# GpSimd background work by slot, VectorE order, and renewal of keys and values in a two-layer cross attention

**Trace summary.** One profiled execution on the slowest core, in us unless ns is written; L12 is line 12 of the kernel. 1 busy time (PEld: TensorE's weight loads), 2 busy tenths in 40 slices (PEclk: granted clock), 3 DMA queues, 4 the chain that ended last, 5 costly groups with the idle time before them and its releaser, 6 DMA issues.

```text
span 1216.4 us, 26715 instructions
## 1 busy us (share of the span) xinstructions
PE 1080.3 (89%) x8720; PEld 852.8 (70%) x8720; DVE 896.7 (74%) x1860; ACT 728.5 (60%) x1119; POOL 731.5 (60%) x977
## 2 busy tenths in 40 slices
PE   5876889999989998999989998999999999999876
PEld 4765667777767776777767876777777777777654
DVE  5854777786768777787867777787768868777865
ACT  3444666565666665566656656666655656666552
POOL 3214355666758575766747666675746667675855
PEclk9977999999999999999999999999999999999998
DMA  7547375666756575676646566475566656565533
GB/s 271 159 127 145 95 155 113 152 138 128 161 93 150 117 151 125 128 161 110 165 81 162 121 147 138 105 172 108 139 110 153 137 128 161 103 147 112 126 81 91
DMA packets 389155, 163.19 MB, mean 134 GB/s; under 512 B 354413, under 2 KB 354925, under 8 KB 389025
## 3 DMA queue, kind: packets, MB, share of 16 engines
q1 hardware_dynamic: 389025, 161.49, 59.3%
HBM read 39.42 MB, written 21.32 MB: 50 GB/s over the span
## 4 chain that ended last, share of the span: by engine, by line
PE 57%; issue 11%; ACT 11%; DVE 8%; POOL 6%; DMA 3%; SPq 2%; ACTq 1%; POOLq 0%; DVEq 0%
PE misc L644 23%; PE misc L755 11%; PE scores L775 11%; PE heads_out L791 8%; PE misc L741 4%; ACT k_now L920 3%; DVE prob L1144 2%; POOL zc L556 2%; ACT prob L931 2%; ACT xT L897 2%; DMA probT<-part 2%; ACT part L930 1%; ACT zc L904 1%; POOL part L567 1%; POOL rstd L503 1%
## 5 line engine op out<-in xcount | busy, mean ns | idle before, releaser
L567 POOL TENSOR_TENSOR part<-prob,part 128x616 f16<-128x616 f32 x256 | 348.3, 1363 | 377.1 <-ACT prob L931 371.6
L644 PE MATMUL misc<-xT,w_q 128*128 128x512 f32 x1536 | 406.2, 411 | 3.9 <-DVE xT L1116 3.9
L644 PEld LDWEIGHTS misc<-xT,w_q 128*128 128x128 f32 x1536 | 286.0, 193 | 64.3 <-DVE xT L1116 4.7
L930 ACT ACTIVATE part<-prob 128x616 f16<-128x616 f32 x256 | 182.7, 714 | 201.7 <-DVE prob L1144 141.5
L775 PE MATMUL scores<-k_now,q_all 128*128 128x308 f16 x1536 | 258.6, 307 | 14.9 <-DVE prob L1144 14.9
L791 PEld LDWEIGHTS heads_out<-v_now,probT 128*128 128x128 f16 x3840 | 163.1, 100 | 149.0 <-issue 63.3
L791 PE MATMUL heads_out<-v_now,probT 128*128 128x66 f16 (+1 forms) x3840 | 193.0, 204 | 83.9 <-DVE zc L1162 36.4
L1144 DVE TENSOR_TENSOR prob<-scores,top 128x616 f32<-128x616 f32 x256 | 203.5, 795 | 14.6 <-POOL part L567 6.8
L1136 DVE TENSOR_REDUCE top<-scores 128x8 f32<-128x616 f32 x256 | 199.7, 780 | 15.0 <-issue 13.4
L755 PE MATMUL misc<-w_o,cT 128*128 128x512 f32 x768 | 210.6, 415 | 0.1
L895 ACT ACTIVATE q_all<-misc,cols 128x512 f16<-128x512 f32 x128 | 87.9, 687 | 170.2 <-PE misc L644 169.8
(11 more groups left out here) (90 smaller groups left out, 1013.2 us busy)
## 6 DMA issues: line engine op xcount, KB each, us to landing
xnew<-x SPq DMA_DIRECT2D x64, 256.0 KB, 2.9
xin<-xnew SPq DMA_DIRECT2D x64, 256.0 KB, 2.5
result<-zc SPq DMA_DIRECT2D x64, 256.0 KB, 2.5
v_now<-value_images SPq DMA_DIRECT2D x32, 396.0 KB, 3.7
probT<-part SPq DMA_TRANSPOSE x512, 2.6
value_images<-v_now SPq DMA_DIRECT2D x2, 1584.0 KB, 7.9
x<-w_turned SPq DMA_DIRECT2D x3, 1024.0 KB, 6.6
x<-wk SPq DMA_DIRECT2D x1, 1024.0 KB, 9.2
```

What stands on the lines that cost most here:

```text
L567: pool.tensor_tensor(parts[LO][u % 2][:, 0:UK], prob[u % 2], parts[HI][u % 2][:, 0:UK], ALU.subtract).then_inc(s_plow, 1)
L644: mm = pe.matmul(dst, w[a][:, k, g * P:(g + 1) * P], act[b][:, k, :], start=(n == 0), stop=(n == 3 * KC - 1))
L930: act.activation(parts[HI][u % 2][:, 0:UK], p, ACT.Exp).then_inc(s_phigh, 1)
```

**Old kernel.**

| what | value |
|---|---|
| time, median of 3 | 1218.48 us |
| profiled execution: its own time / its span | 1218.26 / 1216.4 us |
| TensorE matmul busy | 1080.3 us (89%) |
| VectorE, ScalarE, GpSimd busy | 896.7, 728.5, 731.5 us |
| mean granted TensorE clock | 0.951 |
| chain that ended last: TensorE / issue / ScalarE / VectorE / GpSimd | 57 / 11 / 11 / 8 / 6% |
| of it the key copies (k_now L920) / the last scale (zc L556) | 3% / 2% |
| key copies | 128 of 718 ns on ScalarE, 91.9 us |
| value renewals | 32 of 396 KB |

**Computes.**

```
layer 0: y = x  + softmax(q k^T / sqrt(32)) v      q from layernorm(x), k and v from layernorm(ctx)
layer 1: z = y  + softmax(q k^T / sqrt(32)) v Wo + bo      q from y, k and v from ctx
result    = layernorm(z) * gamma + beta
```

**Change tried.** Keys: the four ScalarE copies per layer and block are replaced by four DMA copies per layer and batch, and the values also are renewed once per batch. VectorE: the reciprocal of the denominators goes ahead of the second low part, and the normalisation of the heads ahead of the statistics. GpSimd, and with it the statistics on VectorE, the last norm on ScalarE and the stores: other slots. The diff, without the parts that only count semaphores or serve the last rounds:

```diff
+            def renew_keys(layer, b):
+
+                if not exists(b) or b % PER_BATCH:
+                    return
+                if b == 0:
+                    sp.wait_ge(s_clear, 7)
+                    sp.wait_ge(s_klow, 2 * KC)
+                else:
+                    sp.wait_ge(s_scores, unit(layer, b - 1, UNITS - 1))
+                for part in range(GH):
+                    r = slice(part * HD, (part + 1) * HD)
+                    sp.dma_start(k_now[layer][r, :, :, part * C:(part + 1) * C], k_all[layer][r, b // PER_BATCH])\
+                      .then_inc(s_k[layer], 16)
+
             def renew_values(layer, b):
 
-                if not exists(b):
-                    return
-                n = b // PER_BATCH
-                if isinstance(b, int) and b == 0:
+                if not exists(b) or b % PER_BATCH:
+                    return
+                if b == 0:
                     sp.wait_ge(s_place, 16 * len(places) * 2)
                 else:
                     sp.wait_ge(s_pv, unit(layer, b - 1, UNITS - 1))
-                src = v_images[layer]
-                sp.dma_start(v_now[layer][:], src[:, n]).then_inc(s_v[layer], 16)
+                sp.dma_start(v_now[layer][:], v_images[layer][:, b // PER_BATCH]).then_inc(s_v[layer], 16)
...
                         if at == (0, 2):
+                            renew_keys(1, m - 1)
+                        elif at == (0, 3):
                             store(m - 2, 0)
-                        elif at == (0, 3):
                             renew_values(1, m - 1)
...
                         elif at == (1, 0):
                             keep(m + 1, 2)
+                            if m >= 0:
+                                renew_keys(0, m + 1)
...
-                            renew_values(0, m + 1)
-                            if not late:
+                            if m >= 0:
+                                renew_values(0, m + 1)
...
                         if at == (0, 1):
-                            finish(m - 2, 0)
                             if steady:
                                 x_columns(m + 1, 2)
+                        elif at == (0, 2):
+                            finish(m - 2, 0)
                         elif at == (0, 3):
                             if steady:
                                 x_columns(m + 1, 3)
@@ -599,26 +621,30 @@
                             last_columns(m - 2, 1)
                         elif at == (0, 5):
                             add_x(m, 1, odd)
+                        elif at == (0, 6):
                             finish(m - 2, 1)
                         elif at == (0, 7):
+                            if not late:
+                                last_columns(m - 2, 2)
                             add_x(m, 2, odd)
                         elif at == (1, 0) and not late:
-                            last_columns(m - 2, 2)
+                            finish(m - 2, 2)
                         elif at == (1, 1):
                             last_columns(m - 2, 2 if late else 3)
                             add_x(m, 3, odd)
-                        elif at == (1, 2):
+                        elif at == (1, 2) and late:
+                            last_columns(m - 2, 3)
+                        elif at == (1, 3):
                             if late:
-                                last_columns(m - 2, 3)
-                            else:
                                 finish(m - 2, 2)
-                            if not is_int(m, -1):
+                            elif not is_int(m, -1):
                                 x_columns(m + 2, 0)
-                        elif at == (1, 3):
-                            finish(m - 2, 2 if late else 3)
-                            if not is_int(m, -1):
+                        elif at == (1, 4):
+                            if late:
+                                finish(m - 2, 3)
+                            elif not is_int(m, -1):
                                 x_columns(m + 2, 1)
-                        elif at == (1, 4) and late:
+                        elif at == (1, 5) and not late:
                             finish(m - 2, 3)
...
-                        pe.wait_ge(s_k[layer], b * GH + GH)
+                        pe.wait_ge(s_k[layer], (b // PER_BATCH) * (16 * GH) + 16 * GH)
...
-                        elif at == ((1, 2) if late else (1, 1)):
+                        elif at == ((1, 2) if late else (1, 0)):
                             apply_last(m - 2, 2)
...
-                        if layer == 0:
-                            for part in {0: (0,), 1: (1, 2), 2: (3,)}.get(u, ()):
-                                renew_keys(1, m - 1, part)
-                        else:
-                            for part in {0: (0,), 1: (1,), 2: (2, 3)}.get(u, ()):
-                                renew_keys(0, m + 1, part)
...
                 table = {(0, 0): (x_stats, x_aggr, m + 1, 2), (0, 2): (x_stats, x_aggr, m + 1, 3),
-                         (0, 3): (last_stats, last_aggr, m - 2, 1), (0, 7): (last_stats, last_aggr, m - 2, 2),
-                         (1, 0): (last_stats, last_aggr, m - 2, 3), (1, 1): (x_stats, x_aggr, m + 2, 0),
-                         (1, 2): (x_stats, x_aggr, m + 2, 1), (1, 6): (last_stats, last_aggr, m - 1, 0)}
+                         (0, 3): (last_stats, last_aggr, m - 2, 1), (0, 5): (last_stats, last_aggr, m - 2, 2),
+                         (0, 7): (last_stats, last_aggr, m - 2, 3), (1, 0): (x_stats, x_aggr, m + 2, 0),
+                         (1, 1): (x_stats, x_aggr, m + 2, 1), (1, 6): (last_stats, last_aggr, m - 1, 0)}
...
                         take_low(item_at(*step_before(m, layer, u), 0), odd)
                         if ahead:
                             subtract_top(*ahead)
+                        if done:
+                            invert(*done)
                         take_low(item_at(*step_before(m, layer, u), 1), odd)
                         if done:
-                            invert(*done)
+                            norm_heads(odd, *done)
                         stats = stats_at(m, layer, u)
                         if stats:
                             first_part, second_part, b, t = stats
                             first_part(b, t)
-                        if done:
-                            norm_heads(odd, *done)
-                        if stats:
                             second_part(b, t)
```

More of the change, by code:

```diff
@@ L457, in round_ @@
                             keep(m + 1, 1)
-                            store(m - 2, 1)
                         elif at == (0, 7):
                             load(m + 2, 1)
+                            store(m - 2, 1)
                         elif at == (1, 0):
                             keep(m + 1, 2)
+                            if m >= 0:
+                                renew_keys(0, m + 1)
                         elif at == (1, 1):
                             load(m + 2, 2)
+                            if not late:
+                                store(m - 2, 2)
                         elif at == (1, 2):
@@ L468, in round_ @@
                             load(m + 2, 3)
-                            renew_values(0, m + 1)
-                            if not late:
+                            if m >= 0:
+                                renew_values(0, m + 1)
+                        elif at == (1, 4):
+                            if late:
                                 store(m - 2, 2)
-                        elif at == (1, 4):
-                            store(m - 2, 2 if late else 3)
                             if m == -1:
@@ L477, in round_ @@
                             store(m - 2, 3)
+                        elif at == (1, 6) and not late:
+                            store(m - 2, 3)
+            renew_keys(0, 0)
+            renew_values(0, 0)
             for m in range(FIRST, BLOCKS + 1):
@@ L783, in weigh_values @@
                 if u == 0:
-                    pe.wait_ge(s_v[layer], b * 16 + 16)
+                    pe.wait_ge(s_v[layer], (b // PER_BATCH) * 16 + 16)
                 half, y = u % 2, heads_out
@@ L905, in apply_last @@
                                scale=rstd2[:, t:t + 1]).then_inc(s_applied, 1)
-            def renew_keys(layer, b, part):
-                if not exists(b):
-                    return
[L911 to L921, removed]
             def exponent(layer, b, u):
@@ L1174, in stats_at @@
                 table = {(0, 0): (x_stats, x_aggr, m + 1, 2), (0, 2): (x_stats, x_aggr, m + 1, 3),
-                         (0, 3): (last_stats, last_aggr, m - 2, 1), (0, 7): (last_stats, last_aggr, m - 2, 2),
-                         (1, 0): (last_stats, last_aggr, m - 2, 3), (1, 1): (x_stats, x_aggr, m + 2, 0),
-                         (1, 2): (x_stats, x_aggr, m + 2, 1), (1, 6): (last_stats, last_aggr, m - 1, 0)}
```

(5 more changed lines are left out.)

**Forecast.** TensorE sets the pace unless a short VectorE, ScalarE and GpSimd chain stops it. Normalisation waits give 43 us, the clock 10, new waits cost 5: 48 of 1218 us, so 1170 us, range 1143 to 1204 us in 8 of 10.

**Effect.** The edit saved 4.9% of the run time.

The kernel after took 1159.72 us (median of 4, 1155.54 to 1161.73) against 1218.16 us (median of 4) of the kernel before on the same chip: a ratio of 0.9512, 95% interval 0.9478 to 0.9547. The profiled execution has a span of 1159.6 us.

What follows compares the result with a forecast made beforehand.

Steps and rivals of the forecast that it cites:

- main term: TensorE's product with the values waits 65 us for VectorE's normalisation; putting it ahead of the statistics removes about two thirds, 43 us.
- The waits: TensorE's waits for the normalisation of the last heads on VectorE, 64.9 us in 53 waits; about two thirds should go.
- the key copies and the last scale: Background work in crowded ScalarE and GpSimd slots causes the other stalls; 3% and 2% of the span, some 39 and 24 us.
- The clock: TensorE runs at a lower clock after a stall; fewer stalls give back perhaps 10 us.
- The value renewals: Three of four value renewals go too, which only helps the queue; no size given.
- The way to a slower kernel: Tile 3's later last scale and store hold up normalisation by 2 us in 14 rounds: 1246 us; slower has chance 0.08.
- New waits: New short waits take some 5 us of the gain back.

**Why the prediction was right about the time and wrong about the cause.**

The time came out inside the range: 1170 us was forecast, 1143 to 1204 us as the range, and 1159.7 us was measured. The sum behind it was wrong in its main term, so the number came out by luck: 43 us were put on a step that measured some 3 to 5 us, and what filled the gap were two causes that the sum left out. Most of what they gave came as a higher clock, which was put at 10 us and is some 32 us in the traces.

What sets the outcome is that ScalarE works its list in order, and at two places in a round that list was too long; at one of them it also waited for GpSimd. Taking only the key copies off ScalarE gave 1182.0 us, and moving only GpSimd's last scale and shift of one tile by a slot gave 1182.56 us, against 1214.59 us of the kernel before on the same chip; the mean granted clock was 0.972 and 0.970 instead of 0.951. The kernel before, in its timeline, at the place with GpSimd:

```profile
626.55 1.29 POOL L556 TENSOR_TENSOR zc<-zc,rows_bc 128x512 f32<-128x512 f32 x1
...
627.92 1.29 POOL L558 TENSOR_TENSOR zc<-zc,rows_bc 128x512 f32<-128x512 f32 x1
...
629.17 0.19 POOL L501 TENSOR_TENSOR rstd<-mv,eps 128x1 f32<-128x1 f32 x1
...
629.85 0.60 PE L741 MATMUL misc<-ident,zn 128*128 128x128 f32 x4
...
630.61 0.81 ACT L863 ACTIVATE zn<-xnew,shift,rstd 128x512 f32<-128x512 f32 x1 [1.40 <-POOL shift L507]
631.45 0.72 ACT L920 ACTIVATE k_now<-k_all 32x616 f16 x1
...
632.19 0.60 ACT L897 ACTIVATE xT<-misc 128x512 fp32r<-128x512 f32 x1
632.82 0.69 DVE L1116 TENSOR_TENSOR xT<-misc,xT 128x512 fp32r<-128x512 f32 x1 [2.25 <-ACT xT L897]
```

The columns on GpSimd (the scale and shift of the norm) stood behind 2.58 us of last scale and shift; the norm on ScalarE (zn) waited 1.40 us for them; a key copy followed; and the tile whose transposes were done at 630.45 was taken by ScalarE, as xT, at 632.19, 1.7 us late. VectorE, also in order, waited 2.25 us for it, and so the normalisation for which TensorE then waited 1.63 us was late. The other place, in the second half of a round, has no wait for GpSimd, but two key copies in a row:

```profile
592.03 1.03 PE L741 MATMUL misc<-ident,x 128*128 128x128 f32 x8
...
593.99 1.46 ACT L920 ACTIVATE k_now<-k_all 32x616 f16 x2
...
595.48 0.60 ACT L897 ACTIVATE xT<-misc 128x512 fp32r<-128x512 f32 x1
...
597.43 0.86 PE L791 MATMUL heads_out<-v_now,probT 128*128 128x66 f16 x15 [2.08 <-DVE zc L1162]
```

The second of the tiles that were ready at 593.06 was taken 2.4 us later, VectorE waited 0.68 us for it, and TensorE then waited 2.08 us. With keys and values renewed by DMA this wait was 1.31 us; with GpSimd's job moved alone it stayed at 2.08 us. So the key copies cost time at both places and GpSimd's job at one.

In the kernel after the tile of the first place is taken at once:

```profile
602.94 0.80 ACT L889 ACTIVATE zn<-xnew,shift,rstd 128x512 f32<-128x512 f32 x1
...
603.68 0.60 PE L767 MATMUL misc<-ident,zn 128*128 128x128 f32 x4
...
604.32 0.60 ACT L923 ACTIVATE xT<-misc 128x512 fp32r<-128x512 f32 x1 [0.57 <-PE misc L767]
```

Here ScalarE waits for TensorE, not the other way round. On the page TensorE: Matmul & The Clock Gate, in its section Architectural detail, the Trainium skill says that ScalarE and VectorE run their queues strictly in order. The traces agree: the tile was ready at 630.45 us and stood behind the norm and the key copy until 632.19 us.

Point by point:

- The failed step is the main term of the sum: it put 43 of the 48 us on the normalisation going ahead of the statistics on VectorE. That reordering alone gave 1209.96 us, 0.4%, and the waits for the normalisation fell by 9 us. The finished kernel without it took 1162.55 us instead of 1159.72 us, a difference that the intervals do not resolve. The prediction read the wait by the engine that it names and by what stood right ahead on that engine; but VectorE was late because of ScalarE, and 0.70 us of statistics moved behind the normalisation still stood ahead of the next maxima.
- The waits did fall as forecast, from 64.9 to 27.3 us. In the finished kernel with VectorE's old order they were already at 32.3 us (25.2 and 7.1 us): the other two parts together removed most of them. Each of the three parts alone took only 7 to 11 us off them, and the times of these three kernels were 1209.96, 1177.91 and 1182.54 us, so the total of this wait does not tell what a part is worth.
- The prediction named the key copies and the last scale, with 3% and 2% of the chain, some 39 and 24 us, and then left both out of its sum (3% of the span is 36 us and not 39; the chain's unrounded share of the key copies is 2.6%, 32 us). These were the causes. Renewing only the keys by DMA gave 1182.0 us, a ratio of 0.9716, some 34 us; moving only that one last scale and shift by a slot gave 1182.56 us, a ratio of 0.9741, some 31 us. The gains do not add up: the renewal by DMA and all the new slots together, with VectorE's old order, gave a ratio of 0.9554, some 54 us, where each alone gave 0.9683 and 0.9720. At the place with GpSimd both shorten the same list on ScalarE, which is the likely reason; how the overlap divides was not tried.
- The clock was put at 10 us and gave more: in the one profiled execution of each kernel the same 8720 matmuls were 32.1 us shorter in busy time, against 24.7 us of idle time. On the same page, in Part 1 on the clock gate, the Trainium skill says that the clock has two levels, 1.2 and 2.4 GHz, set by how busy the engine has lately been. The traces agree: the six scores matmuls took 1.54 us behind a stall, at a granted clock of 0.50, and 0.79 us elsewhere, at 1.00, and the mean granted clock rose from 0.951 to 0.979 as the stalls went; between 230 and 1070 us it was at the lower level in 5 stretches instead of 22.
- The value renewals were said to help only the queue, and nothing was counted for them. With the keys alone renewed by DMA the kernel took 1182.0 us and with the values too 1177.91 us, with overlapping intervals, so no gain from the values is resolved and that stands.
- The way to a slower kernel, a normalisation held up by the later store of the same tile, did not come: in the trace of after VectorE's normalisation shows no wait for a store.
- New waits took some time back, as was said: those for the turned probabilities rose by 8.6 us, 4.5 us of it in one wait ahead of the loop. Why was not tested.

**What to carry to other kernels.**

A wait is put down to the engine that ended it, and that engine may only pass on another's delay: follow the chain back to the first instruction that is ready and not started, and ask what stands ahead of it in its engine's list. Here that was, at one place, a job of 2.58 us on an engine busy 60% of the time, in a slot ahead of a short job that another engine waited for; moving it one slot gave as much as the whole rearrangement of slots. At the other it was two copies of 0.72 us that no engine is shown to wait for. The shares of the chain came near the single repairs (3% and 2%, 36 and 24 us, were read; 34 and 31 us were measured), but most of either gain was matmuls at a higher clock, which such a share does not count, so that may be chance; and repairs of the same engine's list do not add up.

**What the runs showed of the hardware.**

With keys and values renewed by DMA alone, TensorE waited 54.4 us for the normalisation instead of 64.9 us, in more but shorter pieces (66 of at most 1.6 us instead of 53 of at most 2.5 us). Its idle time fell by only 8.7 us, and the kernel by 38 us: the other 29 us came from the clock, which between 230 and 1070 us was at its lower level in 3 stretches instead of 22. So cutting stalls short went with a gain larger than their sum shows; that the shorter stalls kept the clock up is the likely reading and was not tested apart. With VectorE's order alone TensorE's idle time even rose by 3.6 us, while its busy time fell by 13.8 us, with 13 such stretches (the profiled executions of these two are 10.3 us apart, the ratio gives some 4 us).

A stall that no part of the change touched: VectorE sat 2.56 us in the trace of before, and 2.62 us in that of after, at the same place with nothing that the profile shows to wait for, and in after the scores behind it started 3.82 us late. Waits of the scores of that kind sum to 14.8 us in 5 places of after, and all 5 stretches of lower clock between 230 and 1070 us stand beside them; what causes them was not tried.
